# One layout of 40 expert blocks, both weightings of a unit first, and high parts of layer 1's keys and queries on GpSimd

### Which function is being tuned?

```python
mod = (silu(c) @ wmod).reshape(..., 6, 1, -1)           # per layer: sa, ca, ga, sb, cb, gb
# layer 0
x = x + ga * attn0(layernorm(x) * (1 + ca) + sa)        # 16 heads of 8, softmax(q k / sqrt(8) + rel_bias) v
h = layernorm(x) * (1 + cb) + sb
gates = h @ rW + rb                                     # 8 experts
topk_vals, topk_idx = top_k(gates, 2)
w = scatter(softmax(topk_vals), topk_idx)
moe = sum_e w[:, e] * (gelu(h @ W1[e] + b1[e]) @ W2[e] + b2[e])          # 128 -> 512 -> 128
shared = mean_s (gelu(h @ sW1[s] + sb1[s]) @ sW2[s] + sb2[s])            # 2 shared experts
x = x + gb * (shared + moe)
# layer 1
scores = clip(q k * scale); decay = exp(-1e-4 * |i - j|)
x = x + ga * (softmax(clip(scores * decay)) v) @ Wo
x = x + gb * ffn1(layernorm(x) * (1 + cb) + sb)         # small encoder, 8 experts, top 2, decoder
```

### What does the change do?

One layout of 40 blocks takes the place of 31 + 15. Full blocks of the first 12 tiles come first (at least 17), and each expert's last, not full block is filled up with rows of the last 4 tiles; the plan of the places is computed by that rule. Groups from the fifth on (block 16) are loaded only when the rows of the last tiles have been spread, and these are spread and loaded at other blocks than before. The rows of the next group are turned two blocks ahead of the end of a group, where they were turned at its start. The late steps stand behind blocks -1, 0, 2, 3, 5 and 6 in bunches, where one stood behind each of the first 14. In layer 1's attention the first step of a key or query makes both weighted versions; GpSimd copies both to their high parts, and the second step makes both remainders; the steps of the first three batches are spaced evenly over the slots that have no diagonal work. Some small buffers move.

```diff
 TILES = ((0, NT - TC), (NT - TC, NT))
-
-
-def most_blocks(tiles):
-    return (2 * P * tiles + E0 * (P - 1)) // P
-
-
-BLOCKS = ((0, most_blocks(NT - TC)), (most_blocks(NT - TC), most_blocks(NT - TC) + most_blocks(TC)))
-NBLK = BLOCKS[1][1]
+NBLK = 2 * S // P + E0
+
+NFULL = -(-(2 * P * (NT - TC) - E0 * (P - 1)) // P)
+NHELD = 2 * (NT - TC) + E0
+BLOCKS = ((0, NFULL), (NFULL, NBLK))
 GB = 4
-GROUPS = [(b, min(b + GB, hi)) for lo, hi in BLOCKS for b in range(lo, hi, GB)]
+GROUPS = [(b, min(b + GB, NBLK)) for b in range(0, NBLK, GB)]
+
+NEARLY = NFULL // GB
 GROUP_OF = {b: q for q, (lo, hi) in enumerate(GROUPS) for b in range(lo, hi)}
...
-LATE_SPREAD = 17
-
-FOLD_SHARED = 8
+LATE_SPREAD = ((11, 3), (12, 3), (13, 2))
+
+FOLD_SHARED = 20
 GATES_AT = 16
-FIRST_COLLECT = BLOCKS[0][1] + RW + 1
-
-LOADS_AT = {}
-for _q in range(HS, len(GROUPS)):
-    _b = GROUPS[_q - HS][1] - 1
-    LOADS_AT.setdefault(_b if GROUPS[_q][0] < BLOCKS[0][1] else max(_b, LATE_SPREAD + 2 * TC), []).append(_q)
+FIRST_COLLECT = NHELD + RW
+
+LOADS_AT = {13: (4, 5), 15: (6, 7), 17: (8,), 20: (9,)}
...
         slots = sorted(sorted(range(lo, hi), key=lambda s: (self.busy(s), s))[:len(steps)])
+        if self.L == 1 and b < NG - 1:
+            free = [s for s in range(lo, hi) if self.busy(s) < 2]
+            slots = [free[i * len(free) // len(steps)] for i in range(len(steps))]
         assert len(slots) == len(steps)
...
         kB0 = sb("kB0", [P, S], F32R)
         sq_1 = sb("sq_1", [P, 2, 2, CW], BF16)
-        between = sb("between", [P, 7 * CW // 2])
+        hib2 = sb("hib2", [P, CW], F32R)
+        between = sb("between", [P, 5 * CW // 2])
...
-        LATE_AT = {b: [step] for b, step in enumerate(late)}
+        LATE_AT, i = {}, 0
+        for b, n in ((-1, 1), (0, 4), (2, 1), (3, 3), (5, 3), (6, 2)):
+            LATE_AT[b], i = late[i:i + n], i + n
...
+        UNITS1 = [step for s in sorted(PLAN[1].at) for step in PLAN[1].at[s] if step[0] in ("q", "k")]
...
-                sp.wait_ge(scattered, 16 * 2 * TILES[0 if lo < BLOCKS[0][1] else 1][1])
+                sp.wait_ge(scattered, 16 * 2 * TILES[q >= NEARLY][1])
...
-            for q in range(HX, HS):
+            for q in range(HX, NEARLY):
                 load_rows(q)
...
-                g.indirect_dma_start(gathered(c, a, k), None, ys[0:P * BLOCKS[c == NC - 1][1], :],
+                g.indirect_dma_start(gathered(c, a, k), None, ys[0:P * (NBLK if c == NC - 1 else NHELD), :],
...
             for b in range(NBLK):
-                if b == BLOCKS[1][0]:
-                    pool.wait_ge(slots_ready, 2)
                 weights_of(b)
-                if LATE_SPREAD <= b < LATE_SPREAD + 2 * TC:
-                    if b == LATE_SPREAD:
-                        pool.wait_ge(slots_ready, 2)
-                    spread_rows(*late[b - LATE_SPREAD])
+                for at, n in LATE_SPREAD:
+                    if b == at:
+                        if late_n == 0:
+                            pool.wait_ge(slots_ready, 2)
+                        for k, a in late[late_n:late_n + n]:
+                            spread_rows(k, a)
+                        late_n += n
                 if b == FOLD_SHARED:
                     fold_shared()
                 if b >= FIRST_COLLECT:
                     if b == FIRST_COLLECT:
                         pool.wait_ge(scattered, 16 * 2 * NT)
-                        stored_until(BLOCKS[0][1])
+                        stored_until(NHELD)
                     collect(*first[b - FIRST_COLLECT])
...
             fv = pool.value_load(flag[0:1, 1:2])
             with pool.If(fv > 0):
-                pass
+                for i, step in enumerate(UNITS1):
+
+                    pool.wait_ge(aux_read[1], PLAN[1].use[step] + 1)
+                    done = UNITS1[:i]
+                    pool.wait_ge(q_ready[1], 2 * (1 + sum(u[0] == "q" for u in done)))
+                    pool.wait_ge(k_ready[1], 2 * (NC + sum(u[0] == "k" for u in done)))
+                    g.tensor_copy(hib[:], yb[:])
+                    g.tensor_copy(hib2[:], yb2[:]).then_inc(hi_ready, 1)
...
+            pe.wait_ge(attended, 1)
+            late_steps(-1)
             hidden_block(0)
-            pe.wait_ge(attended, 1)
             pe.wait_ge(w_loaded, 16 * (3 * EARLY + 1))
             for b in range(NBLK):
                 q = GROUP_OF[b]
-                if b == GROUPS[q][0] and q + 1 < len(GROUPS):
+                if b == GROUPS[q][1] - 2 and q + 1 < len(GROUPS):
                     turn_rows(q + 1)
                 if b + 1 < NBLK:
                     hidden_block(b + 1)
                 else:
                     hidden0(0)
                 output_block(b)
-                for step in LATE_AT.get(b, ()):
-                    if step[0] == "aoT":
-                        out_turn(0, step, LATE, aoc)
-                    else:
-                        aux(0, step, LATE)
+                late_steps(b)
...
-            def key_version1(g, c, src):
-
+            def both_weighted(u, c, src, read):
+
+                weighted(1, u, 0, c, src)
+                weighted(1, u, 1, c, src, yb2).then_inc(read[0], 1)
+                dve.wait_ge(*read)
+
+            def keys_split(g, c):
                 cols = slice(CW * c, CW * (c + 1))
-                link(weighted(1, 1, 0, c, src))
-                split(keys(0, g)[:, cols], 1).then_inc(k_ready[1], 1)
-                dve.wait_ge(k_ready[1], 2 * (NC * g + c) + 1)
-
-            def key_version2(g, c, src, read):
-                cols = slice(CW * c, CW * (c + 1))
-                weighted(1, 1, 1, c, src).then_inc(read[0], 1)
-                dve.wait_ge(*read)
-                split(keys(1, g)[:, cols], 1).then_inc(k_ready[1], 1)
-                dve.wait_ge(k_ready[1], 2 * (NC * g + c) + 2)
-
-            def query_version1(b, src):
-                c = b // NG
-                link(weighted(1, 0, 0, c, src))
-                split(qst[:, b % 2, 0, :], 0).then_inc(q_ready[1], 1)
-                dve.wait_ge(q_ready[1], 2 * b + 1)
-
-            def query_version2(b, src, read):
-                weighted(1, 0, 1, b // NG, src).then_inc(read[0], 1)
-                dve.wait_ge(*read)
-                split(qst[:, b % 2, 1, :], 0).then_inc(q_ready[1], 1)
-                dve.wait_ge(q_ready[1], 2 * b + 2)
+                for v_, y_ in enumerate((yb, yb2)):
+                    split(keys(v_, g)[:, cols], 1, y_).then_inc(k_ready[1], 1)
+                    dve.wait_ge(k_ready[1], 2 * (NC * g + c) + v_ + 1)
+
+            def queries_split(b):
+                for v_, y_ in enumerate((yb, yb2)):
+                    split(qst[:, b % 2, v_, :], 0, y_).then_inc(q_ready[1], 1)
+                    dve.wait_ge(q_ready[1], 2 * b + v_ + 1)
+
+            def unit_rest(step):
+
+                dve.wait_ge(hi_ready, NC + 1 + UNITS1.index(step) + 1)
+                for v_, (y_, h_) in enumerate(((yb, hib), (yb2, hib2))):
+                    if step[0] == "q":
+                        rest(qst[:, step[1] % 2, v_, :], 0, y_, h_).then_inc(q_ready[1], 1)
+                    else:
+                        rest(keys(v_, step[1])[:, CW * step[2]:CW * (step[2] + 1)], 1, y_, h_).then_inc(k_ready[1], 1)
+                if step[0] == "q":
+                    dve.wait_ge(q_ready[1], 2 * step[1] + 2)
+                else:
+                    dve.wait_ge(k_ready[1], 2 * (NC * step[1] + step[2]) + 2)
...
-                    key_version1(0, c, b)
-                    key_version2(0, c, b, (unit1_read, c + 2 if c else 1))
+                    both_weighted(1, c, b, (unit1_read, c + 2 if c else 1))
+                    keys_split(0, c)
...
-                    query_version1(b, bank(w.bank[step]))
+                    both_weighted(0, b // NG, bank(w.bank[step]), (w.read, w.use[step] + 1))
...
-                    key_version1(g, c, bank(w.bank[step]))
+                    both_weighted(1, c, bank(w.bank[step]), (w.read, w.use[step] + 1))
...
                 elif step[0] == "q2":
-                    first = ("q",) + step[1:]
-                    query_version2(step[1], bank(w.bank[first]), (w.read, w.use[first] + 1))
+                    unit_rest(("q",) + step[1:])
                 elif step[0] == "k2":
-                    first = ("k",) + step[1:]
-                    key_version2(step[1], step[2], bank(w.bank[first]), (w.read, w.use[first] + 1))
+                    unit_rest(("k",) + step[1:])
...
                 if piece == 1:
-                    link(v.tensor_scalar(nb_i[:, 0, :], c_[:, n - 1, :], float(P - 1), None, ALU.add))
+                    if part == 0:
+                        link(v.tensor_scalar(nb_i[:, 0, :], last, 0.0, None, ALU.add))
+                    else:
+                        link(v.tensor_tensor(nb_f[:], last, rest_, ALU.add))
+                        link(v.tensor_scalar(nb_i[:, 0, :], nb_f[:], 0.0, None, ALU.add))
```

(108 more changed lines are left out.)

### Where does the old version spend its time?

One profiled execution on the slowest core, in us unless ns is written; L12 is line 12 of the kernel. 1 busy time (PEld: TensorE's weight loads), 2 busy tenths in 40 slices (PEclk: granted clock), 3 DMA queues, 4 the chain that ended last, 5 costly groups with the idle time before them and its releaser, 6 DMA issues.

```text
span 1387.7 us, 21685 instructions
## 1 busy us (share of the span) xinstructions
PE 1232.5 (89%) x8421; PEld 462.0 (33%) x8421; DVE 603.5 (43%) x1516; ACT 1085.5 (78%) x1020; POOL 150.3 (11%) x175
## 2 busy tenths in 40 slices
PE   5699999999999998899988698899999999998895
PEld 4322222223222222898655222222222222222332
DVE  6555534335335443442255566624324234231456
ACT  2399999999999998355422488899999999999462
POOL 2230000000000150455130000000000000000130
PEclk9799999999999999899999799999999999999996
DMA  2111412311211122312010100000000000000001
GB/s 66 49 47 56 145 49 66 115 64 62 62 46 47 56 82 76 88 52 81 22 29 1 36 1 1 1 1 1 1 1 1 1 1 1 1 1 2 1 0 31
DMA packets 62739, 50.15 MB, mean 36 GB/s; under 512 B 14237, under 2 KB 60024, under 8 KB 62632
## 3 DMA queue, kind: packets, MB, share of 16 engines
q1 hardware_dynamic: 60584, 44.50, 10.5%
q0 software_dynamic: 2048, 4.20, 1.0%
HBM read 39.41 MB, written 9.27 MB: 35 GB/s over the span
## 4 chain that ended last, share of the span: by engine, by line
PE 57%; ACT 15%; DVE 14%; issue 13%; DMA 1%; SPq 0%; DVEq 0%; POOL 0%; POOLq 0%; ACTq 0%
PE ps L1481 20%; ACT sb_pr L1081 14%; PE ps L1461 12%; PE ps L1621 3%; PE ps L1612 3%; PE ps L1645 2%; PE ps L1348 2%; PE ps L1631 2%; DVE sb_pr L2185 2%; DVE sb_yb L1898 2%; PE ps L1759 1%; DVE ps L2192 1%; PE ps L1356 1%; DVE sb_hib L1878 1%; DVE sb_qst L1875 1%
## 5 line engine op out<-in xcount | busy, mean ns | idle before, releaser
L1081 ACT ACTIVATE sb_pr<-ps 128x1536 f32<-128x1536 f32 (+1 forms) x684 | 934.7, 1500 | 59.0 <-PE ps L1461 51.4
L1481 PE MATMUL ps<-sb_pr,sb_vh 128*9 128x512 f32 x3072 | 406.7, 602 | 1.6 <-DVE sb_pr L2185 1.3
L1461 PE MATMUL ps<-sb_qst,sb_kst 32*128 32x512 f32 (+3 forms) x1664 | 273.8, 477 | 35.5 <-ACT sb_pr L1081 26.4
L1461 PEld LDWEIGHTS ps<-sb_qst,sb_kst 32*128 32x128 f32 x1664 | 109.1, 184 | 387.3 <-ACT sb_pr L1081 343.4
L2185 DVE TENSOR_TENSOR sb_pr<-sb_pr,sb_tb 128x1024 f32<-128x1024 f32 (+7 forms) x108 | 111.1, 1064 | 75.8 <-ACT sb_pr L1081 74.6
L1481 PE MATMUL ps<-sb_pr,sb_vlo 128*9 128x512 f32 x1024 | 135.0, 599 | 2.7 <-DVE sb_pr L2185 2.5
L1461 PE MATMUL ps<-sb_qst,sb_kB 32*128 32x512 f32 (+3 forms) x576 | 94.1, 459 | 22.8 <-ACT sb_pr L1081 22.0
L2192 DVE TENSOR_TENSOR ps<-ps,sb_dtri 128x384 f32<-128x384 f32 (+2 forms) x128 | 52.0, 430 | 115.5 <-PE ps L1461 115.5
L1137 ACT ACTIVATE sb_hb<-ps,sb_wring 128x128 f32<-128x128 f32 x184 | 52.6, 368 | 60.4 <-PE ps L1612 60.4
L1461 PEld LDWEIGHTS ps<-sb_qst,sb_kB 32*128 32x128 f32 x576 | 38.6, 184 | 159.5 <-ACT sb_pr L1081 143.4
L2198 DVE COPY sb_ot<-ps 128x512 f32<-128x512 f32 x32 | 22.1, 691 | 147.5 <-PE ps L1481 147.5
(11 more groups left out here) (318 smaller groups left out, 1083.8 us busy)
## 6 DMA issues: line engine op xcount, KB each, us to landing
sb_tb<-relrows SPq DMA_DIRECT2D x32, 768.0 KB
sb_wres<-in_L_ffn_W_dram SPq DMA_DIRECT2D x16, 256.0 KB, 6.2
hs<-sb_zrow SPq DMA_DIRECT2D x1, 2944.0 KB, 15.3
ys<-sb_ysb SPq DMA_DIRECT2D x46, 64.0 KB, 1.5
sb_xn<-hs SPq DMA_DIRECT2D x5, 256.0 KB, 3.8
sb_hsb<-hs SPq DMA_DIRECT2D x5, 256.0 KB, 4.0
sb_x<-in_L_attn_x_dram SPq DMA_DIRECT2D x4, 256.0 KB, 4.4
sb_w<-in_L_ffn_sW_dram SPq DMA_DIRECT2D x4, 256.0 KB, 4.9
```

The lines of the kernel that those rows point to most:

```text
L1081: a_.activation(probs(L, lo, hi), ps[:, b:b + hi - lo, :], ACT.Exp).then_inc(exp_done[L], 1)
L1461: last = mm(ps[:, n % (SL * SLOTS), lo:hi], keys(v, g)[part, P * kb:P * (kb + 1)], qst[part, b % 2, v, lo:hi], start=True, stop=True)
L1481: last = mm(ps[32 * h:32 * h + VM, 6 + b % 2, :], v_[:, kb, GH * g + h, 0:VM], probs(L, GH * t + h, GH * t + h + 1)[:, 0, :], start=(kb == ...
```

### What were the times without the change?

| | before |
|---|---|
| device time, median of 3 | 1383.02 us (1382.01 to 1383.91) |
| time of the profiled execution | 1389.49 us |
| its span in the profile | 1387.7 us |
| mean granted TensorE clock, share of full | 0.964 |
| TensorE matmul busy | 1232.5 us (89%) |
| ScalarE busy | 1085.5 us (78%) |
| VectorE busy | 603.5 us (43%) |
| GpSimd busy | 150.3 us (11%) |
| chain that ended last, by engine | PE 57%, ACT 15%, DVE 14%, issue 13% |
| one weighting on VectorE (L1898, mean) | 691 ns |
| one cast to the high part on VectorE (L1878, mean) | 451 ns |
| one copy of weights on GpSimd, 128x516 (L933, at 600.12 us) | 0.62 us |

### What did the forecast say?

The prediction took the expert blocks as bound by TensorE and the second attention by ScalarE's exponentials. About -6 us from the blocks and -6 us from the attention summed to -12 us: 1371 us, range 1361 to 1381.

### Did it help?

The edit saved 0.84% of the run time.

| | before | after |
|---|---|---|
| device time, median of 4 | 1382.53 us (1382.01 to 1383.91) | 1370.58 us (1368.15 to 1374.54) |
| ratio, 95% interval | | 0.9916 (0.9894 to 0.9939) |
| time of the profiled execution | 1389.49 us | 1368.15 us |
| its span | 1387.7 us | 1366.4 us |
| mean granted TensorE clock | 0.964 | 0.969 |

What follows compares the result with a forecast made beforehand.

Steps and rivals of the forecast that it cites:

- Six blocks of 2.2 us fewer: Expert blocks, bound by TensorE: 46 blocks become 40 at about 2.2 us each, -13 us, all on the path.
- A stall of 4.8 us for the rows of block 16: Expert block loop: rows of block 16 onward load only after block 13 is read; estimated stall 4.8 us.
- 2.5 us of low clock behind it: Expert block loop: matmuls run slower for a few microseconds after a TensorE wait; 2.5 us added.
- The blocks net about -6 us: Expert blocks: the -13 us less the 4.8 us stall and 2.5 us of slow matmuls, about -6 us.
- may cost another 1 or 2 us: Plan of the last tiles: more small VectorE operations, packed behind fewer blocks; 1 or 2 us, carried by the range.
- The second attention gives -6 us: Second attention, 800 to 890 us: casts on GpSimd and spaced steps let diagonals through; -6 of 10.5 us extra ScalarE idle.
- The way to slower: VectorE waits for GpSimd's high parts, about 1 us in 27 units, and blocks lose their 13 us: 1395 us; slower 0.08.
- The sum: Whole kernel: -6 us from the blocks and -6 us from the second attention make -12 us, so 1371 us.

### Why was the prediction right in its sum and wrong in two of its terms?

The time was forecast at 1371 us and came at 1370.58, ratio 0.9916 (0.9894 to 0.9939). The main cause of the measured gain is in the second attention: TensorE no longer waits to start a key product until VectorE has read the PSUM bank of the one before. That wait was 6.6 us before and 0 after; ScalarE waited 8.5 us less for scores, and the attention went from 496.5 to 487.4 us. About 1.6 of these 9.1 us are a lower clock at the start of the attention in the execution of before. With layer 1's part of the change alone the kernel took 1373.74 beside 1386.23 us, and with the same low clock at its start the attention took 489.1 us for 496.5. The steps between show the same cause: with the higher clock at its start the attention took 495.1 us with the old layer 1 part (key products wait 6.6 us, ScalarE 23.5 for TensorE), 490.7 with the change but without its even spacing (3.6 and 19.3), and 487.4 with the whole change (0 and 16.0).

Point by point:

- **Six blocks of 2.2 us fewer, -13 us, all on the path.** Right: four blocks of the steady loop take 8.6 us before and after, and TensorE's waits in it are 0.4 us or less.
- **A stall of 4.8 us for the rows of block 16, and 2.5 us of low clock behind it.** Right in kind, a little large: 3.81 us, and 2.3 us for the clock. With those rows loaded ahead of the loop the same stretch took 10.7 us for 16.75. The granted clock was 0.53 of full in the 5.7 us behind the wait, close to the lower of its two levels (1.2 GHz), and 1.00 (2.4 GHz) from 611 us on. The Trainium skill, "TensorE: Matmul & The Clock Gate", Part 1, names these two levels; the trace agrees: the same eight matmuls took 1.92 and 1.06 us.
- **The blocks net about -6 us.** Too much for the change: -2.9 us in the traces (107.4 to 104.5, repeated at 104.3). The term that failed is "may cost another 1 or 2 us", which stood in the range and not in the sum: the late steps and spreads packed behind fewer blocks. They cost 3.75 us in waits alone, 1.87 for VectorE while it computes the last places and 1.04 and 0.84 for GpSimd, which copies the weights of the next blocks behind spreads of 0.96 us each; GpSimd was left out of the sum. How often the clock falls behind such a wait differs from kernel to kernel: with only the blocks' part changed the stage took 101.6 us, 5.8 less than before, with waits of the same sum, and with the change but without the spacing in layer 1, which leaves the code of the blocks as it is, 101.8 us. The largest share of the 2.9 us between is the clock behind the 2.35 us wait for the last tiles' layer norm: eight matmuls took 2.08 us with the whole change and 1.16 us in these two. With the blocks' part alone the kernel was 6.9 us faster (4.4 to 9.4). So the -6 is met where the clock stays up, and missed by 3 where it falls; what decides it is not shown.
- **The second attention gives -6 us, because shorter units and spacing let the diagonals through.** The size was too small by 1.5 us (-7.4 and -7.7 us in two pairs of equal clock; -9.1 in the first pair, with 1.6 of clock), and the mechanism was wrong. ScalarE's wait for the diagonals was 5.9 us before and 5.5 after. With the casts back on VectorE the kernel took 1370.39 us beside 1372.01 for the change, and the attention 487.75 us, at the lower clock at its start, at which it took 489.1 with the casts on GpSimd: taking the two casts of a unit from VectorE is worth nothing that can be measured. Without the spacing the attention took 490.7 us: the spacing is worth 3.3 of the 7.7 us, by parting the units so that the product does not meet the bank still in use, and not by the diagonals. The other 4.4 us came with the two weightings ahead of the casts; that run had the casts on GpSimd, so that the order alone gives them is argued from the kernel without GpSimd. The waits that the prediction did not look at, TensorE's own, named the cause: the key product for the weighting, 6.6 us.
- **The way to slower: VectorE stands waiting for GpSimd, 1 us in each of 27 units.** The waits came, 25 of them and 33.8 us in all, 1.35 us in each unit of the crowded stretch, and cost next to nothing: TensorE waited 2.1 us for the queries' remainders, and 0.8 us with the casts back on VectorE. The time that the prediction gave this way, 1395 us, does not follow from its terms: 27 us of waits on the path, with the blocks' 13 us given back, would be about 1410 us.
- **The sum.** That it met the time within 1 us is luck: the blocks fell 3 us short, the attention gave 1.5 us more for another reason than the one given, and the four executions of the change lie 6.4 us apart.

What stays open: the parts alone gave 12.5 and 8.2 us, the whole 11.4 to 12. By the times, layer 1's part alone is worth as much as the whole, and what the blocks' part adds to it is not resolved; the traces show 7.4 to 7.7 us for layer 1's part and 2.9 to 5.8 for the blocks. The last stage, which no kernel changed, took 105 us at a granted clock of 0.96 and 109 to 112 us at 0.85 to 0.92, so a few microseconds of each figure may be clock. That it is the clock in the executions without a trace is argued, not shown. About 1 us of the attention's 7.4 to 7.7 is more than the 6.6 us of waits for the bank, and has no line of its own.

### What carries over to other kernels?

Where a step's result passes through a PSUM bank that the next step needs, do all reads of the bank first and the arithmetic that only reads SBUF behind them, and space such steps apart: here the scores stood behind the key product that waited for its bank, and so ScalarE, the bounding engine, waited too. Look for such a place in TensorE's waits and not in the busy time of VectorE; taking the casts off VectorE moved nothing here. Before a stage's gain is read from two traces, compare the granted clock of that stage in both. When fewer iterations of a loop are to bring time, list what was hidden behind the ones that go (loads, spreads, weight copies), on every engine, and count each wait and the low clock behind it.

### What did the runs show of the hardware?

- Two weightings of the same bank behind each other took 1.29 us, where one alone takes 0.69: the second costs 0.60.
- After waits of equal length the granted clock fell in some kernels and not in others: 1.87 us ahead of block 8 was followed by eight matmuls in 1.67 us after the change (granted clock 0.61), and in 1.16 us with the blocks' part alone (1.00). Behind the 2.35 us wait for the last tiles' layer norm they took 2.08 us (0.61) after the change, and 1.16 us (1.00) with the same code of the blocks but without the spacing in layer 1.
- One indirect DMA of 128 rows held GpSimd 0.96 us, more than the copy of a block's weights (0.62 us), so three between two copies, with the gaps between them, put the second copy 3.7 us behind the end of the first (591.33 to 595.00).
